# Attention heads split into two float32r parts and stacked two to a tile, biases as row products, x loaded first

### Which function is being tuned?

```python
x = x + tanh(g_xattn[0]) * cross_attention(layernorm(x), ctx, ctx, mask, Wq,bq, Wk,bk, Wv,bv)   # 16 heads of 16
x = x + tanh(g_ffn[0])   * expert_choice_ffn(layernorm(x), gate_w, w_gate, w_up, w_down)       # 8 experts, each takes its 64 best tokens
x = x + tanh(g_xattn[1]) * causal_attention(layernorm(x), ctx, ctx)                            # 16 heads of 16, no projections
x = x + tanh(g_ffn[1])   * shared_and_routed_ffn(layernorm(x), w_shared_in, w_shared_out, w1_shared, w2, w_gate, gate_bias)

# attention, for one head:
scores = q @ k.T / sqrt(16)      # layer 0: - 10000 * (1 - mask); layer 1: keys after the query are hidden
h = softmax(scores) @ v          # q = x @ Wq.T + bq and so on in layer 0; layer 1 uses the layernorm and ctx as they are
```

### What does the change do?

- q and k are split into two float32r parts instead of three bfloat16 ones. Three products (48 rows, 50 in layer 0) lie in a stack of 64 rows, and two heads share the 128 partitions of one tile. A head's products use 64 partitions or fewer. Turning takes 16 float32 transposes of 128x128 for q or k instead of 32 bfloat16 ones.
- A head's scores by query, and then the scores by key of the head six before it, are issued as one piece. Both lie in the same half of the partitions.
- The causal mask is added per score bank by two products of 64 rows by 256 columns (`identb`, and copies of it and the masks with the halves exchanged) instead of two of 128 rows by 128 columns.
- The biases and gains are one row in HBM. A float32 product of a row of ones by that row writes them into PSUM (`spread`), and the projections accumulate onto it.
- x is loaded first; ctxT, wk and the row are issued by ScalarE's queue. ScalarE makes only six weight pieces ahead of q's parts in layer 1, and the other eight after it has copied the turned q.

```diff
...
-PRODUCTS = 6 * W
-ROWS = (PRODUCTS + 3, PRODUCTS)
+PRODUCTS = 3 * W
+ROWS = (PRODUCTS + 2, PRODUCTS)
+STACK = 64
+VECS = 3 * D + NE1 + 4
...
+Q_STACK = (slice(0, 2), 2)
+K_STACK = (slice(0, 3, 2), 1)
...
+        def stacked(nat, t, which):
+            return nat[:, t, :, 0:PRODUCTS].rearrange("p h (r w) -> p h r w", w=W)[:, :, which, :]
+        def heads(ap):
+            return ap.rearrange("p (h w) -> p h w", w=W)
+        def of_pair(n):
+            return n // 2, slice(STACK * (n % 2), STACK * (n % 2) + STACK)
...
         def _(sp):
-            sp.dma_start(ctxT_s[:], ctxT).then_inc(loaded["ctxT"], 16)
-            sp.dma_start(wk_s[:], wk).then_inc(loaded["wk"], 16)
             sp.dma_start(xs[:], x).then_inc(loaded["x"], 16)
-            sp.dma_start(bk_s[:], bk.partition_broadcast(P)).then_inc(loaded["bk"], 16)
             sp.dma_start(wq_s[:], wq).then_inc(loaded["wq"], 16)
             sp.dma_start(maski[:], mask).then_inc(loaded["mask"], 16)
-            for dst, src in ((graw[:, 0:2], g_xattn), (graw[:, 2:4], g_ffn)):
-                sp.dma_start(dst, src.partition_broadcast(P)).then_inc(loaded["gains"], 16)
-            for dst, src in ((bq_s, bq), (bv_s, bv)):
-                sp.dma_start(dst[:], src.partition_broadcast(P)).then_inc(loaded["bias"], 16)
             sp.dma_start(wv_s[:], wv).then_inc(loaded["wv"], 16)
             sp.dma_start(gw0[:], gate0).then_inc(loaded["gate0"], 16)
             sp.dma_start(ctx_s[:], ctx).then_inc(loaded["ctx"], 16)
             sp.dma_start(gw1[:], wg1).then_inc(loaded["gate1"], 16)
-            sp.dma_start(gb1[:], gbias.partition_broadcast(P)).then_inc(loaded["gate1"], 16)
...
+            def high(layer, what, t, src):
+                nat, which = ((q_nat, Q_STACK), (k_nat, K_STACK))[what == "k"]
+                act.activation(stacked(nat, t, which[0]).bitcast(F32R), bcast(heads(src), 2, 2), ACT.Copy)\
+                   .then_inc(A[layer][what + "_hi"], 1)
...
+            act.dma_start(ctxT_s[:], ctxT).then_inc(loaded["ctxT"], 16)
+            act.dma_start(wk_s[:], wk).then_inc(loaded["wk"], 16)
+            act.dma_start(vecs[:], vectors).then_inc(loaded["vecs"], 16)
+            act.wait_ge(tg_ps, 1)
+            act.activation(tg[:], bank(7)[:, 0:4], ACT.Tanh).then_inc(tg_ready, 1)
+            for t in range(TT):
+                act.wait_ge(k_ps, t + 1)
+                high(0, "k", t, bank(SCORE_K[t])[:, 0:D])
+            act.wait_ge(xnT_ps[0], 1)
+            act.activation(xnT[:], bank(TURN[2]).rearrange("p (a b) -> p a b", a=DT), ACT.Copy).then_inc(xnT_ok[0], 1)
+            for t in range(TT):
+                act.wait_ge(q_ps, t + 1)
+                high(0, "q", t, bank(SCORE_Q[t])[:, 0:D])
+            take_k(0, TURN)
+            take_q(0)
+            act.wait_ge(tg_ready, 1)
+            for t in range(TT):
+                act.wait_ge(v_ps, t + 1)
...
+            act.wait_ge(const_pool, N_CONST)
+            for name, src in (("identb", identb), ("causal_q", causal_q), ("causal_k", causal_k)):
+                for half_ in range(2):
+                    to, of = slice(STACK * half_, STACK * half_ + STACK), slice(STACK * (1 - half_), STACK * (1 - half_) + STACK)
+                    act.activation(turned[name][to, :], src[of, :], ACT.Copy).then_inc(turned_ok, 1)
...
             table(ACT.Exp, 1)
 
-            for i, (raw, part_of) in enumerate(PIECES):
-                if i == 0:
-                    act.wait_ge(loaded["w2"], 16)
-                    act.wait_ge(up_ps, CHUNKS - 3)
-                elif i == 4:
-                    act.wait_ge(loaded["w1"], 48)
-                    act.wait_ge(up_ps, CHUNKS)
-                    act.wait_ge(down_ps, CHUNKS - 2)
...
+            def high_parts(first, last):
+                for i, (raw, part_of) in enumerate(PIECES):
+                    if first <= i < last:
+                        if i == 0:
+                            act.wait_ge(loaded["w2"], 16)
+                            act.wait_ge(up_ps, CHUNKS - 3)
+                        elif i == 4:
+                            act.wait_ge(up_ps, CHUNKS)
+                            act.wait_ge(down_ps, CHUNKS - 2)
+                        elif i == 2 * NE1 // 2:
+                            act.wait_ge(loaded["w1"], 48)
+                        act.activation(part_of[HI], raw, ACT.Copy).then_inc(w_hi, 1)
+            high_parts(0, 6)
+            for t in range(TT):
+                act.wait_ge(A[1]["q32_ok"], t + 1)
+                high(1, "q", t, q32[:, t, :])
+            take_q(1)
+            high_parts(6, len(PIECES))
             attention(1)
...
+            def low(layer, what, t, src):
+                nat, which = ((q_nat, Q_STACK), (k_nat, K_STACK))[what == "k"]
+                dve.wait_ge(A[layer][what + "_hi"], t + 1)
+                dve.tensor_tensor(stacked(nat, t, which[1]).bitcast(F32R), heads(src), stacked(nat, t, 0), ALU.subtract)\
+                   .then_inc(A[layer][what + "_lo"], 1)
 
 
             dve.memset(zerosb[:], 0.0).then_inc(zeros_ok, 1)
+            dve.memset(ones_row[:, 0, :], 1.0).then_inc(zeros_ok, 1)
+            dve.memset(ones_row[:, 1, :], SCALE).then_inc(zeros_ok, 1)
             dve.wait_ge(loaded["x"], 16)
             moments(0)
-            dve.wait_ge(loaded["bk"], 16)
...
-            dve.wait_ge(k32_ok, TT)
-            parts(dve, chain, 0, "k", k32, rk, k_nat, K_PLACES, ALL_HEADS)
-            def value(t):
-                dve.wait_ge(bias_ok, 2)
...
+            for t in range(TT):
+                low(0, "k", t, bank(SCORE_K[t])[:, 0:D])
+            for t in range(TT):
+                low(0, "q", t, bank(SCORE_Q[t])[:, 0:D])
             for g in range(NG):
                 if KEYS_BY[0][g] == "dve":
                     dve.wait_ge(A[0]["kt_ps"], g + 1)
-                    dve.tensor_copy(k_t[0][0:ROWS[0], GH * g:GH * (g + 1), :],
-                                    bank16(TURN[g])[0:ROWS[0], :].rearrange("p (h s) -> p h s", h=GH)).then_inc(A[0][f"kt_ok{g}"], 1)
+                    dve.tensor_copy(k_t[0][:, 2 * g:2 * g + 2, :], bank(TURN[g]).rearrange("p (j s) -> p j s", j=2))\
+                       .then_inc(A[0][f"kt_ok{g}"], 1)
             take_q(0)
...
-            def turn_stack(nat, rows, g, b):
-                for hh in range(GH):
-                    for t in range(TT):
-                        last = pe.transpose(bank16(b)[0:rows, hh * S + t * P:hh * S + (t + 1) * P], nat[:, GH * g + hh, t, 0:rows], identb[:])
+            def turn_stack(nat, g, t, b):
+                for j in range(2):
+                    h = GH * g + 2 * j
+                    last = pe.transpose(bank(b)[:, j * S + t * P:j * S + (t + 1) * P], nat[:, t, h:h + 2, :].rearrange("p h r -> p (h r)"), ident[:])
...
+                def keys_of(n):
+                    p, of = of_pair(n)
+                    return p, slice(of.start, of.start + rows)
+                def by_query(n, t):
+                    p, of = keys_of(n)
+                    keys = (S, (t + 1) * P)[layer]
+                    return pe.matmul(bank(SCORE_Q[n % 2])[:, t * (S, P)[layer]:][:, 0:keys], q_t[of, p, t * P:(t + 1) * P], kt[of, p, 0:keys],
+                                     start=(t == 0), stop=(layer == 0), skip_group_check=True)
+                def by_key(n, t):
+                    p, of = keys_of(n)
+                    lo = (0, t * P)[layer]
+                    return pe.matmul(bank(SCORE_K[n % 2])[:, t * S:t * S + S - lo], kt[of, p, t * P:(t + 1) * P], q_t[of, p, lo:S],
+                                     start=(t == 0), stop=False, skip_group_check=True)
+                def minus_maxima(n, t):
+                    p, of = of_pair(n)
+                    lo = (0, t * P)[layer]
+                    return pe.matmul(bank(SCORE_K[n % 2])[:, t * S:t * S + S - lo], head_row[of, p % 2, :], mT[of, n // GH, lo:S],
+                                     start=False, stop=(layer == 0), skip_group_check=True)
+                def hide(n, b, causal, name):
+                    _, of = of_pair(n)
+                    to = bank(b).rearrange("p (t s) -> p t s", t=TT)[:, :, 0:P]
+                    pe.matmul(to, identb[of, :], bcast(causal[of, :], 1, TT), start=False, stop=False, skip_group_check=True)
+                    return pe.matmul(to, turned["identb"][of, :], bcast(turned[name][of, :], 1, TT), start=False, stop=True, skip_group_check=True)
+                def before_by_query(n):
...
+                def step(n, m):
+                    if n is not None:
+                        before_by_query(n)
+                        by_query(n, 0)
+                        last_q = by_query(n, 1)
+                        if layer:
+                            last_q = hide(n, SCORE_Q[n % 2], causal_q, "causal_q")
+                        last_q.then_inc(a["a_ps"], 1)
+                    if m is not None:
+                        before_by_key(m)
+                        for t in range(TT):
```

(108 more changed lines are left out.)

238 lines of the change are left out of this document (88 added, 150 removed).

### What did one profiled run look like?

How to read it: one execution, slowest core, us unless ns; L and a number is a source line. 1 busy time by engine, 2 the same in 40 slices (tenths; PEclk the granted TensorE clock), 3 DMA queues, 4 the chain that set the end, 5 groups by cost and what they waited for, 6 DMA issues and landing times.

```text
span 182.8 us, 2892 instructions; the slowest of 8 cores (180.8 to 182.8 us)
## 1 busy us (share of the span) xinstructions
PE 159.9 (87%) x1127; PEld 94.8 (52%) x1127; DVE 92.7 (51%) x247; ACT 64.4 (35%) x109; POOL 38.1 (21%) x64
## 2 busy tenths in 40 slices
PE   6866679998779899999999999967767998999993
PEld 1555537644264434434543543624456764389882
DVE  0389998836559702102110111148796747554864
ACT  2045715665074004222022022679631452154000
POOL 2289950000200130000000000011999300100000
PEclk9999987999988999999999999999996999999999
DMA  7669999999930008999999999910000000000000
GB/s 141 155 140 333 333 308 341 342 308 341 308 151 0 0 2 229 260 326 305 351 326 310 339 317 335 350 62 0 0 2 4 0 4 0 0 0 4 0 29 29
DMA packets 5341, 31.01 MB, mean 170 GB/s; under 512 B 1360, under 2 KB 2000, under 8 KB 3152
## 3 DMA queue, kind: packets, MB, share of 16 engines
q1 hardware_dynamic: 5328, 30.83, 53.1%
HBM read 30.56 MB, written 0.26 MB: 169 GB/s over the span
## 4 chain that ended last, share of the span: by engine, by line
PE 57%; DVE 21%; DMA 9%; ACT 6%; issue 2%; POOL 1%; SPq 1%; POOLq 0%; DVEq 0%; ACTq 0%
PE ps L999 13%; PE ps L1078 10%; DMA wso_s<-in_ws_out 7%; PE ps L1023 5%; PE ps L840 4%; PE ps L858 4%; PE ps L842 3%; DMA xs<-in_x 3%; PE ps L770 2%; PE ps L976 2%; PE ps L1010 2%; PE ps L810 2%; DVE top L671 2%; PE ps L813 2%; DVE mparts L578 2%
## 5 line engine op out<-in xcount | busy, mean ns | idle before, releaser
L999 PE MATMUL ps<-gu_s,k_t 128*64 128x512 f32 x128 | 30.5, 600 | 0.0
L770 PE MATMUL ps<-zerosb 128*128 128x512 bf16 x87 | 26.0, 411 | 4.2 <-DVE zerosb L617 1.0
L457 ACT ACTIVATE probs<-ps 128x512 f32<-128x512 f32 (+1 forms) x32 | 17.2, 543 | 23.5 <-PE ps L844 13.7
L695 DVE TENSOR_TENSOR probs<-probs,ps 128x512 f32<-128x512 f32 x8 | 5.5, 688 | 34.2 <-PE ps L999 32.7
L338 POOL TENSOR_SCALAR rs<-mv 128x2 f32<-128x2 f32 x4 | 0.8, 192 | 97.5 <-DVE mv L542 97.5
L840 PE MATMUL ps<-q_t,k_t 99*128 99x256 bf16 (+1 forms) x64 | 17.0, 278 | 0.1
L842 PE MATMUL ps<-mT,head_row 128*128 128x256 bf16 x64 | 16.3, 276 | 0.0
L770 PEld LDWEIGHTS ps<-zerosb 128*128 128x128 bf16 x87 | 7.8, 104 | 16.2 <-POOL rs L339 2.2
L492 ACT ACTIVATE probs<-ps 128x512 f32<-128x512 f32 x8 | 4.8, 598 | 32.0 <-PE ps L999 32.0
L1023 PE MATMUL ps<-wd_s,probs 128*64 128x256 f32 x128 | 15.2, 381 | 0.0
L999 PEld LDWEIGHTS ps<-gu_s,k_t 128*64 128x64 f32 x128 | 8.3, 136 | 12.4 <-issue 11.7
(11 more groups left out here) (207 smaller groups left out, 291.8 us busy)
## 6 DMA issues: line engine op xcount, KB each, us to landing
gu_s<-in_gate_up SPq DMA_DIRECT2D x8, 2048.0 KB, 18.4
wd_s<-in_down SPq DMA_DIRECT2D x8, 1024.0 KB, 19.1
w_s<-in_w SPq DMA_DIRECT2D x1, 2048.0 KB, 13.9
wsi_s<-in_ws_in SPq DMA_DIRECT2D x1, 512.0 KB, 10.6
w_s<-in_w1s SPq DMA_DIRECT2D x1, 512.0 KB, 11.0
ctxT_s<-in_ctxT SPq DMA_DIRECT2D x1, 256.0 KB, 3.5
wk_s<-in_wk SPq DMA_DIRECT2D x1, 256.0 KB, 3.8
xs<-in_x SPq DMA_DIRECT2D x1, 256.0 KB, 5.2
```

The costliest lines, as they stand in the source:

```text
L457: act.activation(probs[g % 2][:, h, 0:width], bank(SCORE_K[h % 2])[:, 0:width], ACT.Exp).then_inc(a["p_ok"], 1)
L770: pe.matmul(bank(b).rearrange("p (a b) -> p a b", a=4), zerosb[:], bcast(zerosb[:], 1, 4), start=True, stop=True, skip_group_check=True)
L999: last = pe.matmul(bank(banks[j % 2])[64 * e:64 * e + 64, :], xin[:, d, 2 * pair + e, :], gu_s[j % GU_SLOTS][:, w, e, d, :], start=(d == 0 ...
```

### How long did it take before?

| | |
|---|---|
| time, median of 3 runs | 184.67 us (184.42 to 184.81) |
| profiled execution, slowest of 8 cores | span 182.8 us (180.8 to 182.8 us) |
| busy over the span | PE 159.9 (87%), DVE 92.7 (51%), ACT 64.4 (35%), POOL 38.1 (21%) |
| 0 to 20 us (loads, projections, splits) | PE 13.73, DVE 11.40, ACT 7.43, POOL 12.09 us busy |
| 27 to 50 us (attention of layer 0) | PE 21.03, DVE 14.88, ACT 11.33, granted clock 0.95 |
| 60 to 130 us (experts of layer 0) | PE 66.71, DMA share 0.71, granted clock 1.00 |
| 129 to 139 us (layer 1's attention, first part) | PE 6.13, DVE 9.68, ACT 3.17, POOL 10.00, granted clock 0.98 |
| 139 to 151.5 us (its second part) | PE 12.44, DVE 7.12, ACT 5.57, POOL 4.30, granted clock 0.88 |

### What did the forecast say?

Different limits were assumed for head, stretch before layer 1's attention, and that attention (second part TensorE-bound); experts and last block unchanged. Sum +0.5 - 1.3 + 2.4 = +1.6 us gave 186.3 us, between 182.0 and 189.5.

### Faster or slower?

Run time went up by 18.9%.

The changed kernel takes 221.05 us (median of 4 runs, 219.1 to 221.16) beside 184.74 us for the kernel before: ratio 1.189, 95% interval 1.180 to 1.198. It is slower by 36 us. Its profiled execution spans 219.4 us on the slowest core (214.7 to 219.4).

A forecast was written before the change was run, and what follows sets the result against it.

The forecast's parts named there:

- the columns are the same, I count nothing: Layer 0's attention: mask products have the same columns as before, so no change in time was counted.
- two mask products of 256 columns cost 2.4 us net: Layer 1's attention, TensorE-bound second part: wider mask products add 2.9 us, less about 0.5 us of overlap.
- allowance for overlap: Layer 1's attention: about 0.5 us taken off the mask cost where neighbouring heads overlap on different rows.
- 0.5 us longer on balance: Head: bias row wait and row products (3 to 5 us of TensorE) against earlier x and shorter split: +0.5 us.
- 1.3 us gained: Before layer 1's attention: normalized x to first score falls from 4.3 to 3.0 us with one pass each, no wait.
- The strongest way to the other side: Head gains 2 us, half-row products make masks cost only 1 us: 182.4 us; chance of faster 0.33.

The follow-up runs named there:

- both causes taken away: Changed kernel with attention products contracting over all 128 partitions and the head's bias row products and their wait left out: 187.51 us, ratio 1.0175.

### Why the prediction missed by 35 us

**The main cause.** The change made the kernel 36 us slower (221.05 against 184.74 us), and most of it is TensorE's clock. In the changed kernel the score, maximum and mask products of a head contract over 64 or fewer of the 128 rows, and the granted clock on the slowest core is 0.57 on average through both attentions (0.50, which is 1.2 GHz, from 31 to 60 us and from 152 to 186 us) where it was 0.93 before. The attentions take 35.6 and 43.6 us instead of 24.0 and 26.3. Two runs show that the rows are the reason. With all these products widened to 128 rows (which sums the scores of two heads) and their number, order, types and columns kept, the clock came back to 1.00 and 0.94, the attentions took 23.3 and 29.4 us, and the time fell to 195.3 us. With the kernel before cut to 64 rows, in bfloat16, its clock fell to 0.53 and 0.58 on the slowest core and its time rose from 185.9 to 208.0 us, so float32r is not needed for the loss. That it is the clock that costs, and not the fewer rows as such, shows on single cores that kept it: in a run that left the changed attention as it is and altered only the bias products, layer 0's attention took 24.4 us at a granted clock of 1.00 on one core and 35.6 us at 0.57 on another. Why a few cores keep the clock with the same instructions is open, and so is where the limit lies: 96 and 99 rows kept the clock, 64 and fewer did not, and nothing between was run.

The Trainium skill, page "TensorE: Matmul & The Clock Gate", Part 1, ties the clock to how busy TensorE has recently been, with 1.2 GHz for idle and 2.4 GHz for busy. The two levels agree with this trace. But TensorE was busy 33.5 of 35.6 us and 39.9 of 43.6 us in the stretches where the clock was low, so here busy time alone does not decide, and the measurement goes ahead of the page.

**Layer 0's attention: "the columns are the same, I count nothing".** This step failed, by 11.6 us on the slowest cores (12.0 by the medians). The columns were the same; the rate at which they run was taken for granted. The profile of the kernel before gave no row with half of the array, and the prediction carried its clock over to products of another shape. At full clock the step nearly holds: 23.3 us on 128 rows, and 24.4 us on 50 and 64 rows on a core that kept its clock, against a median of 22.7 before.

**Layer 1's attention: two mask products of 256 columns cost 2.4 us net.** The mask term was real and small, but as the whole cost of the stage it failed: the stage grew by 17.4 us. With the clock back and 128 rows, the second mask product costs 1.95 us (28.20 against 26.25 us with one), where the prediction had 2.9 before and 2.4 after its allowance for overlap; over a third of its 3.2 us of TensorE time was hidden. The other 15 us are the clock (43.6 against 28.2 us on a core at full clock).

**The head: 0.5 us longer on balance.** The sign was right, the size was 6.1 us on the slowest cores and 3.8 us by the medians. Six row products were priced at 3 to 5 us, which fits: 3.7 us for the four in front of the keys' projection and 1.2 us for the two of the values. The wait for the bias row was named and given no price: the row landed 5.6 us after its issue, and TensorE's first product on it started at 7.46 us, where the keys' projection had started at 5.13 us. And the earlier x, set against all this, was worth nothing, as TensorE works in order: x was ready 2.5 us earlier, its statistics starting at 4.4 instead of 6.9 us, and its transposes stood behind the row products and the keys' projection until 15.1 us. Speed came on top. Behind the one-row products the keys' projection took 3.68 to 3.78 us on all eight cores; behind the same products over 128 rows, 127 of them zeros, it took 1.89 to 2.97 us. The queries' projection was slow (3.69 us instead of 1.99) only on the slowest core. In the kernel before, too, either projection was fast on some cores and slow on others, 1.97 to 3.78 us, which one core's rows did not show. Widening the row products, whose output is the same, took the kernel from 221.05 to 215.44 us, 3.9 us of it in the head of the slowest core and 1.8 us in the last block; leaving the row products out took it to 214.97.

**In front of layer 1's attention: 1.3 us gained.** This held in kind: one pass each on ScalarE and VectorE, without a wait for the weight pieces, brought the first score from 4.28 to 3.35 us behind the normalized x on the slowest cores, 0.9 us where 1.3 were predicted. Of that only 0.2 to 0.7 us reached the first maximum (6.89 us from the statistics on, against a median of 7.13 and 7.57 on the slowest core): from the first score to the first maximum it is now 0.74 instead of 0.49 us, probably because the first piece of scores carries two masks of 256 columns.

**The strongest way to the other side** said that products on half of the rows take less time than their columns say. There is some overlap, and it is the smaller effect. A step of layer 1 in the changed kernel, timeline of TensorE alone at 1.2 GHz:

```profile
172.50 0.47 PE L773 MATMUL ps<-k_t,q_t 48*128 48x128 f32 x1
172.61 0.33 PE L787 MATMUL ps<-mT,head_row 64*128 64x128 bf16 x1
172.74 0.42 PE L794 MATMUL ps<-causal_k,identb 64*128 64x256 bf16 x1
172.78 0.52 PE L773 MATMUL ps<-k_t,q_t 48*128 48x256 f32 x1
172.95 0.42 PE L795 MATMUL ps<-causal_k_turned,identb_turned 64*128 64x256 bf16 x1
```

The next head's scores (L773, on the other 64 rows) start between the last products of the head before. One whole step takes 1.50 us from start to start, where its 2176 columns at 1.2 GHz would take 1.81 (an estimate at one column a cycle). So the overlap gives back 0.3 us a step and the clock takes twice the time.

**What stays open.** With all products on 128 rows and the head's row products left out the kernel is still 1.75% slower than before (187.51 us, interval 1.0 to 2.5%), about 3 us. The second mask product is 1.95 us of it on cores at full clock, and 0.7 us on three others. Some 1.5 us come and go in the last block: its chain of 102 products took 17.52 us on every core before and 19.00 us on four of eight cores after, with the granted clock of the block's products at 0.90 on the slowest. Why the clock dips there is open.

### What carries over to other kernels?

Count the rows that a product contracts over, not only its columns: packing two heads into the halves of a tile saved instructions and passes but no columns, and lost the clock in both attentions. Before a change that makes TensorE's main products narrower, run the old kernel with its contraction cut to the new row count; it shows the price (here 22 us) without writing the new layout. A product that stands early in TensorE's queue must not wait for a late load. One-row products early in a kernel are worth trying on all 128 rows, filled with zeros: here that left what followed them faster. And look at more than the slowest core: one slow projection there made its head 1.8 us longer than the median.

### What did the runs show of the hardware?

- With score, maximum and mask products on 48 to 64 rows the granted clock averaged 0.53 to 0.58 in an attention of the slowest core, in bfloat16 as in float32r, although TensorE was busy over 90% of the time. With the same instructions on 128 rows it was 0.94 to 1.00. A few cores kept 0.98 to 1.00 on 64 rows in layer 0's attention (three of eight in one execution).
- Float32r on 128 rows is not dear: layer 0's attention took 23.3 us with it and a median of 22.7 us in bfloat16.
- Going between products on all rows and products on half of them seems to cost TensorE time. One 512-column product of zeros on 128 rows and two score products take 0.75 us a round in the changed kernel, where the scores use 50 rows (timeline, TensorE, before the clock fell):

```profile
29.18 0.39 PE L732 MATMUL ps<-zerosb 128*128 128x512 bf16 x1 [1.15 <-ACT v_aug L429]
29.50 0.50 PE L773 MATMUL ps<-k_t,q_t 50*128 50x256 f32 x2
29.93 0.39 PE L732 MATMUL ps<-zerosb 128*128 128x512 bf16 x1
```

  and 0.47 us with both causes taken away, where the scores use 128 rows:

```profile
22.72 0.39 PE L732 MATMUL ps<-zerosb 128*128 128x512 bf16 x1 [0.95 <-ACT v_aug L429]
22.76 0.59 PE L773 MATMUL ps<-k_t,q_t 128*128 128x256 f32 x2
23.19 0.39 PE L732 MATMUL ps<-zerosb 128*128 128x512 bf16 x1
```

  The Trainium skill, page "TensorEngine Tiling (Array Packing)", Key Properties, says that changing the tiling mode drains TensorE. The trace agrees, with 0.28 us more a round that has two such changes; that the drain is all of it is not shown.
